# Reordering the front of an eight-core attention and mixing kernel

## The edit

- The four chunks of x are loaded first, from an input laid out so that each partition reads 2 KB in one piece; the identity, the key weights and the small columns go on ScalarE's queue; the rotary table of chunk 0 comes ahead of the rest of the weights, and the other constants last.
- The second half of chunk 0's normalization stays on ScalarE, the first half moves from VectorE to GpSimd; half of one large memset goes from GpSimd to VectorE.
- Each chunk is transposed and multiplied in turn, with two warm matmuls between. The rotary result of the first product is written in place in PSUM; work tiles alternate.
- The split of the last key chunk, divided before between ScalarE and VectorE among loop steps, runs as four operations on VectorE ahead of the loop.
- The halo's rotary step (`rope_halo`, removed) becomes two activations on ScalarE and four operations on GpSimd.
- Values of the chunks stand between the gathers; the halo scores, their maximum and its spread come at steps 5, 7 and 9 in place of 1, 2 and 5, and the warm matmuls around them are dropped.
- In the tail many semaphores are merged into four, with the same waits (not shown).

```diff
-WARM_UP, WARM_WAIT, WARM_START = 14, 5, (6, 3)
+WARM_UP, WARM_COPY_X, WARM_SPLIT = 17, 2, 4
...
-STACK_BANKS = (6, 0, 1, 0)
-V_BANKS = (2, 3, 2, 3)
+STACK_BANKS = (0, 1, 0, 1)
+V_BANKS = (6, 2, 3, 2)
+V_HALF = TILES // 2
+
+LAST_K_STEPS = 4
+
+FILLS = 7
...
-HALO_EARLY = {1: ("halo scores",), 2: ("halo max",), LEAD - 1: ("halo spread",)}
-HALO_AT = {1: ("halo turn",), 20: ("halo v",), 28: ("halo out",), 36: ("halo proj",)}
+HALO_EARLY = {5: ("halo scores",), 7: ("halo max",), 9: ("halo spread",)}
+HALO_AT = {8: ("halo turn",), 20: ("halo v",), 28: ("halo out",), 36: ("halo proj",)}
...
-            x_rows = x_in.rearrange("(c n p) d -> c p n d", c=CHUNKS, p=P)
-
             def load_x(c):
-                sp.dma_start(x[:, c * TPC:(c + 1) * TPC, :], x_rows[c]).then_inc(x_loaded[c], 16)
-
-            load_x(0)
+                cs = slice(c * CHUNK, (c + 1) * CHUNK)
+                sp.dma_start(x[:, c * TPC:(c + 1) * TPC, :].rearrange("p n d -> p (n d)"), x_in[:, cs]).then_inc(x_loaded[c], 16)
+
+            def load_trig(c):
+                sp.dma_start(trig[:, c], trig_in[:, c]).then_inc(trig_loaded[c], 16)
+
+            for c in range(CHUNKS):
+                load_x(c)
+            load_trig(0)
+            sp.dma_start(w_early[:, WQ:].rearrange("p k n -> p (k n)"), w_early_in[:, WQ * P:]).then_inc(early_loaded, 16)
+            for c in range(1, CHUNKS):
+                load_trig(c)
+            sp.dma_start(stack_sel[:].bitcast(F32), sel_in).then_inc(sel_loaded, 16)
             sp.dma_start(const[:], const_in).then_inc(const_loaded, 16)
...
-            sp.wait_ge(filled, 6)
+            sp.wait_ge(filled, FILLS)
...
-            sp.wait_ge(k_low, CHUNKS)
+            sp.wait_ge(k_low, CHUNKS - 1)
+            sp.wait_ge(last_k_split, LAST_K_STEPS)
...
-            pool.memset(v32[:, :, :, VW:STRIP], 0.0).then_inc(filled, 1)
+            pool.memset(v32[:, 0:V_HALF, :, VW:STRIP], 0.0).then_inc(filled, 1)
             pool.memset(nmax_p[:].rearrange("p a q m -> p (a q m)").bitcast(F32), 0.0).then_inc(filled, 1)
             pool.memset(qst[:, PE_STACKED:, :].rearrange("p h t -> p (h t)").bitcast(F32), 0.0).then_inc(filled, 1)
-
-            for c in range(1, CHUNKS):
+            for c in range(CHUNKS):
+                pool.wait_ge(x_loaded[c], 16)
                 pool.wait_ge(shift_ready, c + 1)
-                for n in range(c * TPC, (c + 1) * TPC):
+                for n in range(c * TPC, c * TPC + (TPC // 2 if c == 0 else TPC)):
                     last = pool.tensor_scalar(xn[:, n, :], x[:, n, :], rstd[:, n:n + 1], shift[:, n:n + 1],
                                               ALU.mult, ALU.add)
                 last.then_inc(xn_ready[c], 1)
...
-            pool.tensor_copy(ident_b[:], ident).then_inc(ident_ready, 1)
-            pool.wait_ge(k_low, CHUNKS)
+            pool.wait_ge(k_low, CHUNKS - 1)
+            pool.wait_ge(last_k_split, LAST_K_STEPS)
             stack_k(pool, PE_STACKED, 0)
             stack_k(pool, PE_STACKED + 1, 0)
+            pool.tensor_copy(ident_b[:], ident).then_inc(ident_ready, 1)
+
+            last_two = slice(CHUNK - HALO, CHUNK)
+            pool.wait_ge(const_loaded, 16)
+            pool.wait_ge(trig_loaded[CHUNKS - 1], 16)
+            pool.wait_ge(qh_step, 1)
+            pool.tensor_tensor(qh[:, 0, :], qh[:, 0, :], trig[:, CHUNKS - 1, 0, last_two], ALU.mult)
+            pool.tensor_tensor(qh[:, 1, :], qh[:, 1, :], trig[:, CHUNKS - 1, 1, last_two], ALU.mult).then_inc(qh_step, 1)
+            pool.wait_ge(qh_step, 2)
+            pool.tensor_tensor(qh[:, 2, :], qh[:, 0, :], qh[:, 1, :], ALU.add).then_inc(qh_step, 1)
+            pool.wait_ge(qh_step, 3)
+
+            pool.tensor_tensor(qbd[:].rearrange("p (h n) -> p h n", h=H),
+                               qmask.rearrange("p (h n) -> p h n", h=H),
+                               qh[:, 2, :].unsqueeze(1).to_broadcast([P, H, HALO]), ALU.mult).then_inc(qbd_ready, 1)
...
+            act.dma_start(ident_sb[:], ident_in).then_inc(ident_loaded, 16)
+            act.dma_start(w_early[:, WK:WQ].rearrange("p k n -> p (k n)"), w_early_in[:, WK * P:WQ * P]).then_inc(wk_loaded, 16)
+            act.dma_start(cols[:], cols_in).then_inc(cols_loaded, 16)
...
             deviation(2)
+            copy_turned(1)
             deviation(3)
-            copy_turned(1)
+            preload(1, ACT.Exp)
             copy_turned(2)
             act.wait_ge(cols_loaded, 16)
             k_high_part(0)
             k_mid_part(0)
             k_high_part(1)
             q_mid_part()
+            act.wait_ge(qh_ready, 1)
+            act.activation(qh[:, 0, :], bank(1, 0, HALO), ACT.Identity, bias=col(BQ))
+            act.activation(qh[:, 1, :], bank(1, HALO, 2 * HALO), ACT.Identity, bias=col(BQ_SWAP)).then_inc(qh_step, 1)
+            copy_v(0)
             k_mid_part(1)
             fill_q()
             k_high_part(2)
             fill_k(0, 0)
             k_mid_part(2)
-            k_high_part(3)
-            copy_v(0)
+            fill_k(1, 0)
             copy_v(1)
-            k_mid_part(3)
-            fill_k(1, 0)
+            fill_k(0, 1)
             copy_v(2)
+            fill_k(1, 1)
             copy_v(3)
-            fill_k(0, 1)
-            fill_k(1, 1)
-            preload(1, ACT.Exp)
...
-                a, b = work[:, 0, :], work[:, 1, :]
-                if c >= 1:
-                    dve.wait_ge(k_roped, c)
-                dve.scalar_tensor_tensor(out=a, in0=bank(2 + c % 2), scalar=col(BK), in1=trig[:, c, 0, :],
-                                         op0=ALU.add, op1=ALU.mult)
+                a, b = bank(2 + c % 2), work[:, c % 2, :]
+                if c >= 2:
+                    dve.wait_ge(k_roped, c - 1)
+                dve.scalar_tensor_tensor(out=b, in0=bank(4 + c % 2), scalar=col(BK_SWAP), in1=trig[:, c, 1, :],
+                                         op0=ALU.add, op1=ALU.mult).then_inc(rope_half, 1)
+                dve.scalar_tensor_tensor(out=a, in0=a, scalar=col(BK), in1=trig[:, c, 0, :],
+                                         op0=ALU.add, op1=ALU.mult).then_inc(rope_half, 1)
                 if between:
                     between()
-                dve.scalar_tensor_tensor(out=b, in0=bank(4 + c % 2), scalar=col(BK_SWAP), in1=trig[:, c, 1, :],
-                                         op0=ALU.add, op1=ALU.mult).then_inc(rope_half, 1)
-                dve.wait_ge(rope_half, c + 1)
+                dve.wait_ge(rope_half, 2 * (c + 1))
                 dve.tensor_tensor(kf[:, c * CHUNK:(c + 1) * CHUNK], a, b, ALU.add).then_inc(k_roped, 1)
...
+            def split_last_k():
                 c = CHUNKS - 1
+                dve.wait_ge(k_roped, CHUNKS)
+                dve.tensor_copy(parts_of(0, c), kf[:, last_cs]).then_inc(last_k_split, 1)
                 dve.wait_ge(q_low, 1)
+                dve.wait_ge(last_k_split, 1)
+                dve.tensor_tensor(work[:, 2, :], kf[:, last_cs], parts_of(0, c), ALU.subtract).then_inc(last_k_split, 1)
+                dve.wait_ge(last_k_split, 2)
+                dve.tensor_copy(parts_of(1, c), work[:, 2, :]).then_inc(last_k_split, 1)
+                dve.wait_ge(last_k_split, 3)
+                dve.tensor_tensor(parts_of(2, c), work[:, 2, :], parts_of(1, c), ALU.subtract).then_inc(last_k_split, 1)
...
-                if c == 1:
-
-                    dve.wait_ge(shift_ready, 1)
-                    for n in range(TPC // 2):
-                        last = dve.tensor_scalar(xn[:, n, :], x[:, n, :], rstd[:, n:n + 1], shift[:, n:n + 1],
-                                                 ALU.mult, ALU.add)
-                    last.then_inc(xn_ready[0], 1)
                 variances(c)
             scales(CHUNKS - 1)
             dve.wait_ge(cols_loaded, 16)
-            dve.tensor_scalar(one_less[:], cols[:, MU_R:MU_K + 1], -1.0, 1.0, ALU.mult, ALU.add).then_inc(one_less_ready, 1)
             rope_k(0)
             rope_q()
-            rope_k(1)
-            split_q()
+            rope_k(1, split_q)
             rope_k(2, split_q_low)
             rope_k(3)
-            dve.wait_ge(const_loaded, 16)
-            rope_halo()
+            split_last_k()
...
-                if i == 0:
-                    last_k_rest()
-                if i == 1:
-                    last_k_low()
-                    halo_max()
                 if r == PER_HEAD - 1:
                     join_max(h)
-                if i == PER_HEAD - 1:
+                if i == 6:
+                    halo_max()
+                if i == 8:
                     halo_top()
...
+                if c == 0:
+                    pe.wait_ge(wk_loaded, 16)
                 pe.wait_ge(xnT_ready, c + 1)
                 if c >= 2:
-                    pe.wait_ge(rope_half, c - 1)
-                pe.matmul(bank(2 + c % 2), w_early[:, WK, :], xc, start=True, stop=True)
-                pe.matmul(bank(4 + c % 2), w_early[:, WK_SWAP, :], xc, start=True, stop=True).then_inc(k_ready, 1)
```

(118 more changed lines are left out.)

54 lines of the change are left out of this document (20 added, 34 removed).

## The program it belongs to

```python
x = x + attn_a(layernorm(x))   # 2048 x 128, 16 heads of 8, rotary on q and k, biases on q, k, v
x = x + ffn(layernorm(x))      # mixes each row with the row before it
x = x + attn_b(layernorm(x))   # for each row, attention between its own 16 heads
x = x + ffn(layernorm(x))
# attn_a:
q, k, v = heads(x @ Wq + bq), heads(x @ Wk + bk), heads(x @ Wv + bv)
q, k = rope(q), rope(k)
out = softmax(q @ k.T / sqrt(8)) @ v
return out @ Wp + bp
```

## Baseline

| | |
|---|---|
| median of 3 runs (lowest to highest) | 186.15 us (184.49 to 186.3) |
| span of the profiled execution, slowest core (core 0) | 185.2 us |
| spans of the other seven cores | 179.5 to 181.2 us |
| TensorE matmul busy | 161.8 us, 87% |
| VectorE busy | 130.9 us, 71% |
| ScalarE busy | 114.9 us, 62% |
| GpSimd busy | 60.8 us, 33% |

### Profiler output for the unedited kernel

The page is one execution under the profiler, slowest core; times in us unless marked ns, Lnnn a source line. Parts: engine busy times, 40 slices in busy tenths (PEclk is TensorE's granted clock), DMA queues, the critical chain, the costliest instruction groups (busy, mean ns, idle before and its releaser), DMA issues.

```text
span 185.2 us, 3609 instructions; the slowest of 8 cores (179.5 to 185.2 us)
## 1 busy us (share of the span) xinstructions
PE 161.8 (87%) x1333; PEld 74.8 (40%) x1333; DVE 130.9 (71%) x237; ACT 114.9 (62%) x240; POOL 60.8 (33%) x130
## 2 busy tenths in 40 slices
PE   7489859989868999999999999999887897987883
PEld 2146336722332333343433333333333473576542
DVE  1646999712997897989797997997302456999642
ACT  3222447314597898979889898998974754314151
POOL 8737455160444044532556544120110002110000
PEclk9957996558996999999999999999999999999999
DMA  4995003353444446202222012000000000000000
GB/s 132 224 239 199 30 16 85 96 61 50 55 69 68 60 69 210 20 5 21 25 21 21 11 14 25 2 5 0 0 4 0 0 4 0 0 0 0 4 0 28
DMA packets 6804, 8.67 MB, mean 47 GB/s; under 512 B 1934, under 2 KB 4768, under 8 KB 6784
## 3 DMA queue, kind: packets, MB, share of 16 engines
q1 hardware_dynamic: 5220, 7.07, 16.2%
q0 software_dynamic: 1568, 1.38, 6.6%
HBM read 5.37 MB, written 0.33 MB: 31 GB/s over the span
## 4 chain that ended last, share of the span: by engine, by line
PE 56%; DVE 17%; ACT 13%; DMA 7%; issue 5%; SPq 2%; DVEq 0%
PE psum L1335 17%; PE psum L1318 10%; PE psum L1282 9%; DMA probs<-in_trig 7%; ACT probs L651 6%; PE psum L1154 3%; PE psum L1119 3%; ACT L534 2%; DVE kf L792 2%; PE psum L1344 2%; PE psum L1300 2%; DVE probs L785 2%; DVE probs L789 1%; DVE probs L1040 1%; DVE probs L1024 1%
## 5 line engine op out<-in xcount | busy, mean ns | idle before, releaser
L899 DVE TENSOR_REDUCE mpart<-psum 128x1 f32<-128x1024 f32 x64 | 75.6, 1218 | 10.1 <-PE psum L1282 9.9
L651 ACT ACTIVATE probs<-psum 128x512 f32<-128x512 f32 x128 | 69.6, 596 | 8.0 <-PE psum L1318 5.5
L1335 PE MATMUL psum<-probs,v 128*32 128x256 f32 x512 | 40.9, 397 | 0.0
L1318 PE MATMUL psum<-qmx,kst 50*128 50x256 bf16 x256 | 25.3, 273 | 3.4 <-ACT probs L651 2.3
L1282 PE MATMUL psum<-kst,qst 50*128 50x512 bf16 x128 | 25.6, 399 | 0.3 <-ACT kst L577 0.2
L360 POOL DMA_DIRECT2D kst<-k_parts x42 | 24.4, 590 | 4.3 <-DVE k_parts L840 4.1
L459 POOL CAST nmax_p<-nmax 128x4 bf16<-128x4 f32 x16 | 3.2, 202 | 54.2 <-DVE nmax L906 54.2
L1282 PEld LDWEIGHTS psum<-kst,qst 50*128 50x128 bf16 x128 | 6.2, 93 | 24.7 <-issue 20.4
L1335 PEld LDWEIGHTS psum<-probs,v 128*32 128x32 f32 x512 | 10.9, 109 | 12.6 <-issue 11.3
L1318 PEld LDWEIGHTS psum<-qmx,kst 50*128 50x128 bf16 x256 | 9.6, 94 | 14.0 <-ACT probs L651 8.8
L1119 PE MATMUL psum<-acc_sb 128*128 128x512 bf16 x29 | 10.6, 524 | 1.2 <-DVE acc_sb L842 1.2
(11 more groups left out here) (202 smaller groups left out, 211.6 us busy)
## 6 DMA issues: line engine op xcount, KB each, us to landing
probs<-in_trig SPq DMA_DIRECT2D x4, 512.0 KB, 12.4
x<-in_x SPq DMA_DIRECT2D x4, 256.0 KB, 6.0
w_late<-in_w_late SPq DMA_DIRECT2D x1, 832.0 KB, 5.5
kst<-k_parts SPq DMA_DIRECT2D x14, 48.0 KB
kst<-k_parts POOLq DMA_DIRECT2D x14, 48.0 KB, 2.6
kst<-k_parts SPq DMA_DIRECT2D x14, 32.0 KB
kst<-k_parts POOLq DMA_DIRECT2D x14, 32.0 KB, 2.7
qst<-q_scratch SPq DMA_DIRECT2D x2, 168.0 KB
```

The lines of the kernel that those rows point to most:

```text
L651: act.activation(probs[:, (h // 2) % 2, h % 2, KT_ITEM * g:KT_ITEM * (g + 1), :].rearrange("p t n -> p (t n)"), bank(n % SLOTS), ACT.Exp, ...
L899: dve.tensor_reduce(mpart[:, h % 2, r % QT, r // QT:r // QT + 1], max_banks(i), AX_X, ALU.max).then_inc(max_taken, 1)
L1318: last = pe.matmul(bank((first + half) % SLOTS)[:, k * OWN:(k + 1) * OWN], kst[a:b, h, t * P:(t + 1) * P], qmx[a:b, h % 2, :], start=True, ...
L1335: last = pe.matmul(acc_strips(pair)[STRIP * s:STRIP * (s + 1), :], v32[:, t, 2 * pair + e, :], probs[:, pair % 2, e, t, :], start=(it == 0 ...
```

## Expected

VectorE's wait for the rotary table up to 16.6 us and TensorE's slow-clock stretch from about 29 to 45 us were taken as bounds; 3 + 2.7 + 2 + 1 = 8.7 us, from 186.15 to 177.5 us, range 172.5 to 182.5.

## Timing with the edit

New time over old: 1.0166, so slower.

The change made the kernel slower: 188.17 us median of 4 runs (187.8 to 188.95) against 185.43 us of the kernel before in the same comparison, a ratio of 1.0166 with a 95% interval of 1.0111 to 1.0222. Ratios here leave out executions in which one die was slowed, so they need not equal the quotient of the medians. The forecast was 177.5 us.

A forecast was written before the change was run, and what follows sets the result against it.

The forecast's parts named there:

- The end moves with the start of the loop: Loop from 60 us on: not shortened, only starting earlier; the end should move by nearly what its start moves.
- a clock of 0.56 from 30 to 45 us: Front, about 29 to 45 us: TensorE works through its fixed order at this clock, third maximum only at 45.28 us.
- The warm matmuls go: 2.7 us gained: Ahead of the third maximum: six warm matmuls, 2.67 us, are dropped; counted as 2.7 us gained.
- The halo scores count for nothing, since they are only moved: Ahead of the third maximum: 1.93 us leave but return at step 5 in a full loop, so not counted.
- Spreading the values between gathers lets them run at full clock: 2 us: Sixteen value matmuls, 3.73 us at low clock, 2 us at full; between gathers they also fill waits: 2 us gained.
- The table's first chunk no longer holds up the first rotary step: 3 us: Rotary table's first chunk, 12.17 us, queues behind less and in larger pieces: 3 us gained at the first rotary step.
- The last split costs 2.7 us in one piece, net 1 us gained: Four VectorE operations, some 2.7 us, but without ScalarE round trips and 1.5 us of halo rotary: 1 us net gained.
- The rival, 188.5 us: Later heads' stacks no earlier, moved halo work adds 1.93 us plus waits: 188.5 us; slower by over 1% got 0.04.

## Afterwards

### Why the prediction was wrong

The forecast was 177.5 us; the time is 188.17, and slower than before.

The main cause: in the kernel after, the granted clock of TensorE falls to 0.50 twice in the first steps of the loop, on all eight cores, from about 35 to 45 us and from about 49 to 61 us (medians of the cores, each fall 6.8 to 13.7 us long); before, five of the eight cores kept the full clock from 45 us on. At the full clock TensorE had some room at first (on core 3 of before it was busy 3.53 and 3.93 of 5 us from 45 to 55 us); at half of it TensorE was busy without a pause from 55 to 60 us, and VectorE, which takes the maxima, was busy 3.09 us in place of 4.55.

The steps of the loop are told here by the starts of VectorE's 64 maxima, counted from 0, as medians of the cores. From maximum 2 to maximum 16 it takes 25.7 us in place of 18.6, which is more than the 3.4 us by which maximum 2 comes earlier.

The second fall: from maximum 8 to maximum 16 of the 64 it takes 14.8 us (median of the cores), and 10.4 us on the five cores of before that kept the clock. Cores that ran one program in one execution show what the clock does to these steps. In the kernel before, two cores with 3.4 us of low clock took 11.7 us and one with 10.2 us of it 13.3 us. In the kernel after with TensorE's wait for the maximum of the halo scores filled by six matmuls of zeros, two cores at the full clock took 11.5 us and four with 10.2 us of low clock 15.1 us. So of the 4.4 us between 10.4 and 14.8, about 3.3 are the clock's (14.8 less 11.5), and the 1.1 us between 10.4 and 11.5 came with the halo steps put there and the waits that they bring.

The first fall: from maximum 2 to maximum 6 it takes 7.9 us, and 5.2 us with fifteen matmuls of zeros put exactly into three waits of TensorE, which took the first fall away on all eight cores. The ratio to the kernel before went by these matmuls from 1.0166 to 0.989 (0.9796 to 0.9984). Why the second fall still came there is open.

The clock is not the whole miss. By these figures the two falls cost about 6 us (2.7 and 3.3). Without them the last maximum would come at about 122.8 us in place of 125.1, an estimate from 128.8 less 6: some 2 us gained, and not the 8.7 us that the forecast added up.

Point by point:

- *The end moves with the start of the loop.* This is the step that failed. The start did move: the third maximum came 3.4 us earlier (median of the cores 37.8 against 41.2). The end came 3.7 us later, because the steps between aren't at the rate of the later ones. The forecast read a clock of 0.56 from 30 to 45 us and took it for a feature of that stretch. It was that of core 0 alone: between 20 us and the third maximum its clock was low for 13.7 us, on the other seven cores for 3.4 to 6.8 us. With the work rearranged, the low clock came later, among the steps of the loop, and longer.
- *The warm matmuls go: 2.7 us gained.* Wrong: this counted six of the fifteen, and taken out of the kernel before alone, all fifteen changed the time by a ratio of 0.999 (0.9933 to 1.0048). The loop was 1.3 us ahead at maximum 8, and the clock then fell on every core and took 2.4 us back by maximum 16.
- *The halo scores count for nothing, since they are only moved.* Wrong: moved alone in the kernel before, with the six warm matmuls that stand behind the scores, the halo steps cost a ratio of 1.0098 (1.0025 to 1.0171), about 2 us. On core 3 their maximum then stands on VectorE between two maxima of the loop, TensorE waits 1.06 us for it, and the clock falls right after.
- *Spreading the values between gathers lets them run at full clock: 2 us.* The first two chunks of values took 1.14 and 1.16 us, the last two 1.80 and 2.07 us (core 3): only half came true. With TensorE's three waits filled, both of the last two took 1.16 us.
- *The table's first chunk no longer holds up the first rotary step: 3 us.* The wait for the table went, but the step starts at 18.4 us against 16.1 (medians). VectorE began on the first chunk of x at 6.0 us against 3.8, and VectorE waited 4.8 us (core 3) for a deviation that ScalarE now computes behind a copy. With that order turned back alone the step starts at 16.0 us and the third maximum no earlier (38.0 against 37.8), since VectorE then waits 3.04 us for the cast of the queries.
- *The last split costs 2.7 us in one piece, net 1 us gained.* It took 4.2 us on seven of the eight cores (1.43 + 0.69 + 1.41 + 0.69); it was still ready about 1.5 us earlier than before, 34.5 against 36.0 us (medians).
- *The rival, 188.5 us, from stacks that come late and halo work that is added to a full loop.* The number is near, the mechanism was not this: TensorE shows no wait for the stacks in its first steps, and the front did end earlier. Only the halo part of it was seen, without the clock, so the nearness of the number is luck.

The Trainium skill describes a chain of this kind in TensorE: Matmul & The Clock Gate, section HAM oscillation — how this bites in real kernels: a wait within the loop lets the clock fall, and the next batch of matmuls starts slow, again at every such wait. Its waits are DMA waits of some 3 to 5 us. This case's trace agrees that the clock falls in a loop with waits, and differs in their size: ahead of the falls of the kernel after no wait was longer than 1.3 us on any core. On core 3 TensorE was busy 3.59 us of the 5 ahead of the second fall; the kernel before was busy 3.53 us in the same stretch on the same core and kept its clock. No row here shows what decides between the two.

### What to carry to other kernels

When the start of a loop that keeps TensorE nearly full is moved or rearranged, read the granted clock of all cores in its first steps, before and after, and don't forecast from the slowest core alone. A low clock costs where TensorE has more work than half the clock can carry, 2.7 us over four steps here, and next to nothing where it has room: in the kernel before without its fifteen warm matmuls, four steps took 5.4 and 5.5 us on two cores with a low clock throughout, and with these matmuls 5.1 us at the full clock. Warm matmuls belong where the profile shows TensorE waiting: in the kernel after, fifteen of them made the last maximum 2.9 us later at steps where TensorE had work, and 4.3 us earlier in its waits. Small work for another engine that TensorE waits for, put between the steps of a tight loop, can cost more than its duration: the halo maximum takes 0.68 us, and the move of the halo steps cost about 2 us.

### What the runs showed of the hardware

The four operations of the last split on VectorE took 4.2 us on seven cores of the kernel after (1.43, 0.69, 1.41 and 0.69). On these cores a GpSimd operation of 1.15 us starts with each of the two casts. On core 4 VectorE was first, and its timeline reads

```profile
29.82 0.43 DVE L850 CAST k_parts<-kf 128x512 bf16<-128x512 f32 x1
29.82 1.44 POOL L447 TENSOR_TENSOR probs<-kf,k_parts 128x512 f32<-128x512 f32 x1
30.35 1.46 DVE L853 TENSOR_TENSOR probs<-kf,k_parts 128x512 f32<-128x512 f32 x1
31.84 0.43 DVE L855 CAST k_parts<-probs 128x512 bf16<-128x512 f32 x1
```

Here the cast takes 0.43 us and GpSimd's operation is stretched to 1.44 us, and then the subtraction waits in its turn, 1.46 us for 0.69. Each time the later of the two takes nearly its own time on top of the other's, as if it stood still meanwhile (0.43 and 1.15 us make 1.58, and 1.43 and 1.44 us were measured); undisturbed, the four would take 0.43 + 0.69 + 0.43 + 0.69 = 2.2 us. The Trainium skill says why in SBUF — State Buffer, section Who interferes with whom: casts in the 2-port modes, and operations with two SBUF inputs, share a pair of ports with GpSimd, and the one that is first holds it for its whole instruction. The measured durations agree but for some 0.15 us each.

Cores that run the same program in the same execution differ by several microseconds, in part by whether and for how long their clock fell: 179.4 us and 184.9 us in one execution of the kernel after with its wait for the halo maximum filled. On the first the clock was full from 45 to 60 us; on the second it was 0.54 from 55 to 60, but its third maximum had come 3.7 us later already (40.0 against 36.3), so less than half of the difference goes with the clock. Of an eight-core kernel the slowest core is timed, so a clock kept on some cores only gains little: filling that wait kept it on two of eight cores through the steps concerned, and the ratio to the kernel before went from 1.0166 to 1.0066.
